# Layer normalizations applied on ScalarE, a new order of work, and a batch loop written out, in an attention and expert kernel

## The diff under test

The lists are new: in SLOT the products PV 2 and PV 3 of the previous slot stand side by side, and EXTRA and DRAIN have another order. The application of all three normalizations moves from VectorE to ScalarE, as scale times x plus bias, so GpSimd also makes the bias, -mean times 1/std, from a negated mean that VectorE writes (steps LN2N0, LN2N1 are new). The multiplication by gamma (X1A) and the addition of the residual (X1B) become one wide pass each on GpSimd, on VectorE for the last batch. The loop over batches 2 to 5 is gone; every step is written out.

```diff
 SLOT = [
-    ("S", 0), ("PVL", 1), ("S", 1), ("U", 0), ("x", 0), ("S", 2), ("U", 1), ("S", 3), ("x", 1), ("PVL", 2),
-    ("SEL", 0), ("M", 0), ("S", 4), ("PVL", 3), ("U", 2), ("OE", 0), ("x", 2), ("x", 3), ("S", 5), ("S", 6), ("U", 3),
-    ("N", 0), ("S", 7), ("SEL", 1), ("S", 8), ("x", 4), ("U", 4), ("S", 9), ("PV", 0), ("U", 5), ("SEL", 2), ("x", 5),
-    ("S", 10), ("SPLIT", 0), ("SEL", 3), ("x", 6),
+    ("S", 0), ("PVL", 1), ("S", 1), ("x", 0), ("U", 0), ("S", 2), ("U", 1), ("x", 1), ("S", 3), ("S", 4),
+    ("M", 0), ("PVL", 2), ("PVL", 3), ("SEL", 0), ("U", 2), ("x", 2), ("OE", 0), ("S", 5), ("x", 3), ("S", 6),
+    ("U", 3), ("SEL", 1), ("S", 7), ("U", 4), ("N", 0), ("x", 4), ("S", 8), ("S", 9), ("PV", 0), ("SEL", 2),
+    ("U", 5), ("x", 5), ("S", 10), ("SEL", 3), ("SPLIT", 0), ("x", 6),
...
+    (1, 1): [("LN2S0", -1)],
+    (1, 2): [("C", -2), ("COPY", -2), ("SCATTER0", -2)],
+    (1, 3): [("STB", 1)],
+    (1, 5): [("LN2S1", -1), ("SCATTER1", -2)],
+    (2, 0): [("LN2C", -1), ("LN1S0", 2), ("LN1S1", 2)],
+    (2, 1): [("SCATTER2", -2)],
+    (2, 2): [("LN2N0", -1)],
+    (2, 3): [("W11", 0), ("SCATTER3", -2), ("LN1C", 2), ("LN2N1", -1), ("X1A", -1)],
     (2, 4): [("LN1N0", 2), ("LN1N1", 2), ("X1B", -1)],
     (2, 5): [("LN3S0", -1)],
-    (2, 6): [("X", 2), ("LN3S1", -1)],
-    (3, 0): [("Q", 2), ("SCATTER4", -2), ("SCATTER5", -2)],
-    (3, 1): [("Q2", 2), ("RELOAD", 0)],
-    (3, 2): [("K", 2), ("W11", 0), ("LN3C", -1), ("STORE1", -1)],
-    (3, 3): [("QOUT", 2), ("SCATTER6", -2)],
-    (3, 4): [("K2", 2), ("SCATTER7", -2)],
-    (3, 5): [("LN3N0", -1), ("LN3N1", -1)],
-    (3, 6): [("V", 1), ("LEFT", -2)],
+    (2, 6): [("X", 2), ("STORE1", -1)],
+    (3, 0): [("LN3S1", -1), ("Q", 2), ("SCATTER4", -2), ("SCATTER5", -2)],
+    (3, 1): [("RELOAD", 0), ("Q2", 2)],
+    (3, 2): [("LN3C", -1), ("QOUT", 2)],
+    (3, 3): [("K", 2)],
+    (3, 4): [("SCATTER6", -2), ("K2", 2)],
+    (3, 5): [("SCATTER7", -2), ("LN3N0", -1), ("LN3N1", -1)],
+    (3, 6): [("LEFT", -2), ("V", 1)],
...
+    ("PVL", 1), ("T", -2), ("PVL", 2), ("PVL", 3), ("OE", 0), ("R", -2), ("XB0", -1), ("N", 0), ("XB1", -1),
+    ("TOP", -2), ("A", -1), ("C", -2), ("COPY", -2), ("SCATTER0", -2), ("PROJ", -1), ("LN2S0", -1), 
+    ("LN2S1", -1), ("SCATTER1", -2), ("LN2C", -1), ("LN2N0", -1), ("SCATTER2", -2), ("SCATTER3", -2), ("LN2N1", -1),
+    ("SCATTER4", -2), ("X1A", -1), ("X1B", -1), ("LN3S0", -1), ("LN3S1", -1), ("SCATTER5", -2), ("LN3C", -1),
+    ("SCATTER6", -2), ("SCATTER7", -2), ("LN3N0", -1), ("LN3N1", -1), ("T", -1), ("R", -1), ("TOP", -1), 
+    ("C", -1), ("SCATTER0", -1), ("STORE1", -1), ("COPY", -1), ("SCATTER1", -1), ("SCATTER2", -1), ("SCATTER3", -1),
+    ("SCATTER4", -1), ("SCATTER5", -1), ("SCATTER6", -1), ("SCATTER7", -1),
...
-            for b in range(-2, 2):
-                step(b, b % 2, has(b))
-            with eng.Fori(1, B // 2 - 1) as i:
-                step(2 * i, 0, lambda k: True)
-                step(2 * i + 1, 1, lambda k: True)
-            for b in range(B - 2, B):
+            for b in range(-2, B):
...
                     elif name in ("LN1C", "LN2C", "LN3C"):
                         n, j = b + k, int(name[2]) - 1
                         pool.wait_ge(s_mv[j], held(pool, 2 * n + 2))
-                        pool.wait_ge(s_x1 if j == 1 else s_norm[j], held(pool, 2 * n if j == 1 else n))
+                        pool.wait_ge(s_norm[j], held(pool, n))
                         pool.tensor_tensor(rstd[:, j, :], veps[:, j, :], neg_half[:, :], ALU.pow).then_inc(s_coef[j], 1)
+                        pool.wait_ge(s_coef[j], held(pool, 2 * n + 1))
+                        pool.tensor_tensor(nmr[:, j, :], nmean[:, j, :], rstd[:, j, :], ALU.mult).then_inc(s_coef[j], 1)
                         if j == 0 and isinstance(n, int) and n == 0:
-                            pool.wait_ge(s_coef[j], 1)
+                            pool.wait_ge(s_coef[j], 2)
...
+                    elif name in ("X1A", "X1B") and isinstance(b, int) and b + k == B - 1:
+                        pass
+                    elif name == "X1A":
+                        n = b + k
+                        pool.wait_ge(s_norm[1], held(pool, n + 1))
+                        pool.tensor_tensor(z[:, :, :], z[:, :, :], gammab[:, None, :].to_broadcast([P, NT, D]), ALU.mult).then_inc(s_x1, 1)
+                    elif name == "X1B":
+                        n = b + k
+                        pool.wait_ge(s_x1, held(pool, 2 * n + 1))
+                        pool.wait_ge(s_xb, held(pool, 2 * n + 2))
+                        pool.wait_ge(s_norm[2], held(pool, n))
+                        pool.wait_ge(s_x1d, held(pool, 16 * n))
+                        pool.tensor_tensor(x1w[:, :, :], z[:, :, :], xr[:, :, :], ALU.add).then_inc(s_x1, 1)
...
+            def norm(j, n, dst, src, half):
+
+                act.wait_ge(s_coef[j], 2 * n + 2)
+                for i in range(2 * half, 2 * half + 2):
+                    last = act.activation(dst[:, i, :], src[:, i, :], ACT.Identity, bias=nmr[:, j, i:i + 1], scale=rstd[:, j, i:i + 1])
+                if half:
+                    last.then_inc(s_norm[j], 1)
...
+                    elif name in ("LN1N0", "LN1N1"):
+                        act.wait_ge(s_xt, due(n))
+                        act.wait_ge(s_xout, due(16 * n))
+                        norm(0, n, xn, xin[(pb + k) % 2], int(name[4]))
+                    elif name in ("LN2N0", "LN2N1"):
+                        norm(1, n, z, z, int(name[4]))
+                    elif name in ("LN3N0", "LN3N1"):
+                        q = (pb + k) % 2
+                        if isinstance(n, int):
+                            act.wait_ge(s_sc[q], due(64 * (n - q)))
+                        norm(2, n, rows[q][0][:, :, 0:D], x1w, int(name[4]))
...
-                        dve.wait_ge(s_x1 if j == 1 else s_norm[j], held(dve, 2 * n if j == 1 else n))
+                        dve.wait_ge(s_coef[j], held(dve, 2 * n))
                         dve.wait_ge(s_stat[j], held(dve, n + 1))
                         for i in range(NT):
                             last = dve.bn_aggr(mv[:, j, i, :], stats[:, j, i, :])
                         last.then_inc(s_mv[j], 1)
                         dve.wait_ge(s_mv[j], held(dve, 2 * n + 1))
-                        dve.tensor_scalar(veps[:, j, :], mv[:, j, :, 1], EPS, None, ALU.add).then_inc(s_mv[j], 1)
+                        dve.tensor_scalar(veps[:, j, :], mv[:, j, :, 1], EPS, None, ALU.add)
+                        dve.tensor_scalar(nmean[:, j, :], mv[:, j, :, 0], -1.0, None, ALU.mult).then_inc(s_mv[j], 1)
...
-                    elif name in ("LN1N0", "LN1N1", "LN3N0", "LN3N1"):
-                        j, half = int(name[2]) - 1, int(name[4])
-                        if j == 0:
-                            src, dst = xin[(pb + k) % 2], xn
-                            dve.wait_ge(s_xt, due(n))
-                            dve.wait_ge(s_xout, due(16 * n))
-                        else:
-                            q = (pb + 1) % 2
-                            src, dst = x1w, rows[q][0]
-                            if isinstance(n, int):
-                                dve.wait_ge(s_sc[q], due(64 * (n - q)))
-                        dve.wait_ge(s_coef[j], n + 1)
-                        for i in range(2 * half, 2 * half + 2):
-                            last = dve.tensor_scalar(dst[:, i, 0:D], src[:, i, :], mv[:, j, i, 0:1], rstd[:, j, i:i + 1], ALU.subtract, ALU.mult)
-                        if half:
-                            last.then_inc(s_norm[j], 1)
-                            if j == 0 and isinstance(n, int) and n == 0:
-                                zero_k(0)
-                    elif name == "X1A":
-                        dve.wait_ge(s_mv[1], 2 * n + 1)
-                        for i in range(NT):
-                            last = dve.scalar_tensor_tensor(out=z[:, i, :], in0=z[:, i, :], scalar=mv[:, 1, i, 0:1], in1=gammab[:, :],
-                                                            op0=ALU.subtract, op1=ALU.mult)
-                        last.then_inc(s_x1, 1)
-                    elif name == "X1B":
-                        dve.wait_ge(s_coef[1], n + 1)
+                    elif name == "X1A" and isinstance(n, int) and n == B - 1:
+                        dve.wait_ge(s_norm[1], n + 1)
+                        dve.tensor_tensor(z[:, :, :], z[:, :, :], gammab[:, None, :].to_broadcast([P, NT, D]), ALU.mult).then_inc(s_x1, 1)
+                    elif name == "X1B" and isinstance(n, int) and n == B - 1:
                         dve.wait_ge(s_x1, 2 * n + 1)
                         dve.wait_ge(s_xb, 2 * n + 2)
-                        dve.wait_ge(s_norm[2], due(n))
-                        dve.wait_ge(s_x1d, due(16 * n))
-                        for i in range(NT):
-                            last = dve.scalar_tensor_tensor(out=x1w[:, i, :], in0=z[:, i, :], scalar=rstd[:, 1, i:i + 1], in1=xr[:, i, :],
```

(35 more changed lines are left out.)

## The program it belongs to

```python
# x: (8, 512, 128) fp32; 16 heads of 8; 16 experts, 2 chosen; hidden 512
def attn(t):                               # t = layernorm(x)
    q, k, v = split(t @ w_qkv)
    attn = softmax(causal(q @ k.T / sqrt(8)))
    y = (attn @ v) @ w_proj + b_proj + t
    return layernorm(y) * ln_gamma + ln_beta
def ffn(t):                                # t = layernorm(x)
    gate = top2(softmax(t @ Wr + br))
    y_e = relu(t @ W1[e] + b1[e]) @ W2[e] + b2[e]
    return sum(gate[e] * y_e)
x = x + attn(layernorm(x))
x = x + ffn(layernorm(x))
```

## The kernel as it stood

| | value |
|---|---|
| median of three runs | 663.69 us |
| profiled execution, its time and its span | 664.13 us, 662.4 us |
| PE, DVE, ACT, POOL busy over the span | 514.6, 497.0, 347.1, 331.5 us |
| granted TensorE clock over the span | 0.945 |
| first maximum reductions (L1020) from 150 to 350 us, eight to a batch | 33 |
| sum z of projection and residual (L1074), first and last of eight | 113.2, 437.5 us |
| PE in the expert stage, 475 to 630 us | 152.44 of 155 us |

### One profiled run, no edit

One profiled execution on the slowest core, in us unless ns is written; L12 is line 12 of the kernel. 1 busy time (PEld: TensorE's weight loads), 2 busy tenths in 40 slices (PEclk: granted clock), 3 DMA queues, 4 the chain that ended last, 5 costly groups with the idle time before them and its releaser, 6 DMA issues.

```text
span 662.4 us, 16934 instructions
## 1 busy us (share of the span) xinstructions
PE 514.6 (78%) x4293; PEld 339.0 (51%) x4326; DVE 497.0 (75%) x1552; ACT 347.1 (52%) x819; POOL 331.5 (50%) x491
## 2 busy tenths in 40 slices
PE   0238999889789789789788898822499999999930
PEld 0014445445345345345344354311399999999930
DVE  4537786988988988989989689475267777777736
ACT  2304766666566566576566566600155565656520
POOL 7102345343674674674574465754144545454543
PEclk9999999999999999999999899955599999999975
DMA  2343533333244244334348330372222222222138
GB/s 62 87 119 82 146 90 97 90 113 96 83 129 100 86 125 102 98 104 109 100 145 219 102 98 10 120 298 76 73 59 65 61 60 67 59 61 64 56 100 280
DMA packets 61936, 67.78 MB, mean 102 GB/s; under 512 B 8402, under 2 KB 52245, under 8 KB 59456
## 3 DMA queue, kind: packets, MB, share of 16 engines
q1 hardware_dynamic: 56128, 58.22, 31.4%
q0 software_dynamic: 4608, 8.47, 3.8%
q10 hardware_dynamic: 1152, 0.53, 0.3%
HBM read 44.63 MB, written 21.12 MB: 99 GB/s over the span
## 4 chain that ended last, share of the span: by engine, by line
PE 48%; DVE 24%; issue 12%; DMA 6%; POOL 5%; ACT 2%; SPq 1%; DVEq 1%; POOLq 0%; ACTq 0%
PE pU L950 10%; PE pS L960 9%; PE pO L802 7%; PE pU L832 6%; PE pS L818 5%; DVE nmax L1020 3%; PE pU L836 2%; PE pM L790 2%; POOL routed_rows L620 2%; DVE nmax L1025 2%; DVE z L1096 2%; DVE stats L1057 2%; PE pM L880 2%; DVE resid L1041 1%; PE pM L941 1%
## 5 line engine op out<-in xcount | busy, mean ns | idle before, releaser
L669 ACT ACTIVATE pr<-pS 128x512 f32<-128x512 f32 (+1 forms) x352 | 188.4, 559 | 98.1 <-PE pS L818 89.6
L832 PE MATMUL pU<-ks,qs 96*128 96x512 bf16 (+3 forms) x512 | 116.5, 308 | 32.2 <-DMA ks<-k_parts 17.8
L633 POOL DMA_INDIRECT result_rows<-yg,ydest x80 | 79.5, 994 | 91.6 <-ACT yg L748 78.8
L592 POOL TENSOR_SCALAR_AFFINE_SELECT pr<-pr 128x512 f32<-128x512 f32 x128 | 81.4, 640 | 77.8 <-ACT pr L669 77.2
L818 PE MATMUL pS<-qs,ks 128*128 128x256 bf16 (+3 forms) x480 | 106.0, 296 | 1.8 <-ACT pr L669 1.7
L1020 DVE TENSOR_REDUCE nmax<-pU 128x2 f32<-128x1024 f32 x64 | 78.3, 1223 | 35.4 <-PE pU L836 32.2
L802 PE MATMUL pO<-pr,va 128*9 128x512 f32 (+3 forms) x1024 | 93.1, 436 | 14.9 <-POOL pr L592 7.5
L832 PEld LDWEIGHTS pU<-ks,qs 96*128 96x128 bf16 x512 | 45.8, 100 | 91.7 <-issue 26.8
L620 POOL DMA_INDIRECT routed_rows<-rows,dest x64 | 63.9, 998 | 48.5 <-DVE res_row L1165 35.1
L960 PE MATMUL pS<-qs,xnT 128*128 x640 | 84.8, 275 | 0.1
L836 PE MATMUL pU<-maskneg,identb 128*128 128x256 bf16 (+1 forms) x320 | 82.4, 258 | 0.0
(11 more groups left out here) (163 smaller groups left out, 817.6 us busy)
## 6 DMA issues: line engine op xcount, KB each, us to landing
ks<-k_parts SPq DMA_DIRECT2D x48, 192.0 KB
qs<-q_parts SPq DMA_DIRECT2D x16, 384.0 KB
xg<-routed_rows SPq DMA_DIRECT2D x80, 65.0 KB, 1.8
w1s<-L_ffn_W SPq DMA_DIRECT2D x4, 1024.0 KB, 6.3
ks<-result_rows SPq DMA_DIRECT2D x8, 512.0 KB, 6.8
q_parts<-parts SPq DMA_DIRECT2D x16, 192.0 KB, 2.8
k_parts<-parts SPq DMA_DIRECT2D x16, 192.0 KB, 2.7
qs<-q_parts SPq DMA_DIRECT2D x16, 192.0 KB
```

Of the source, the lines that this page charges most:

```text
L592: pool.affine_select(out=diag, in_=diag, compare_op=ALU.is_ge, fill=0.0, base=0, pattern=[[0, G], [1, P]], channel_multiplier=-1).then_inc ...
L633: pool.indirect_dma_start(results[:, :], bass.IndirectOffsetOnAxis(ap=ydest[q][:, 0:1], axis=0), yg[q % 2][:, :], None, bounds_check=2 * B ...
L669: act.activation(prob_of[kb][:, h:h + nh, :], pS[:, (g + i) % 2, 0:nh * QN[kb]].rearrange("p (h q) -> p h q", h=nh), ACT.Exp, scale=SCALE) ...
L832: pe.matmul(dst, qs[0:MROW, p1, h, qt * P:(qt + 1) * P], ks[0:MROW, p1, h, 0:(qt + 1) * P], start=start, stop=False, skip_group_check=True)
```

## A guess before measuring

TensorE and VectorE were taken to limit the repeated batches in turn. From 663.7 us, 17.5 came off for the batches and 2.5 was added for the drain, about 648.5 us, between 638 and 660.

## On the chip

New time over old: 0.9605, so faster.

The changed kernel took 638.19 us, the median of four runs (637.56 to 638.70), against 663.84 us for the kernel before (662.63 to 664.01): ratio 0.9605, interval 0.9579 to 0.9631. The profiled execution has a span of 636.9 us.

A forecast was written before the change was run, and what follows sets the result against it.

The forecast's parts named there:

- The term for the batches: Steady batches: TensorE gets back 2.7 of 6.4 us idle time a batch, 17.5 us over some 6.5 batches.
- Where in the batch: Steady batch: VectorE loses four groups of four passes, partly on the path; TensorE regains 2.7 us, about 45.8 us a batch.
- The written-out steps: Loop over batches: writing out its steps priced at nothing, as the batches ahead of it are already written out.
- The drain: Drain: second normalization no longer overlaps its coefficients, four ScalarE passes of 0.402 us in each chain; about 2.5 us more.
- The rival: Every batch: GpSimd's wide and ScalarE's passes delay selections and exponentials, 2.5 us lost; about 668 us; slower overall: chance 0.09.

## Looking back

### Why the prediction missed the size

The time fell, as forecast, but by 25.7 us and not by 15.2: 638.19 us measured against 648.5, at the very edge of the range of 638 to 660 (the ratio of 0.9605, taken from the 663.69 us that the forecast started from, gives 637.5).

**The main cause.** The largest part of the gain is that the normalizations left VectorE. With only that undone the kernel took 651.10 us (ratio to before 0.9816, against 0.9605 for the change); with the lists of before kept, moving them took the ratio from 0.9958 to 0.9763. So it is worth 2.0 to 2.1% of 664 us, 13 to 14 us; the new lists are worth nearly as much, 1.4 to 1.6%, and the written-out steps 0.4 to 1.0%. The prediction's sum, a gain of 17.5 us in the batches less 2.5 us in the drain, was for the normalizations alone. Its total of 15 us came out, but by luck. In the traces of the two kernels that differ in them (lists old, steps written out) the span fell by 14.9 us: 11.6 from the batches, 4.1 from the start-up and 1.0 from the end, less 1.9 on the way to the expert rows. The term for the batches was 5.9 us too large, and a start-up that the forecast did not have filled most of the gap.

**Where in the batch (right for a steady batch, too large for all).** The forecast took 2.7 us of TensorE's idle time off each of 6.5 batches. With the old lists kept, the steady batch went from 48.2 to 45.6 us, 2.6 us. But only four of the seven spans between batch starts gained 2.6 us; two gained 1.8, one lost 0.3, and the last slots behind them lost 2.1. In the steady batch of the full change the third slot fell from 14.3 to 11.6 us. The windows from 240 to 290 us of these two kernels, steps written out alone and then with the normalizations moved as well:

```profile
240.00:290.00 50.00, 44.12 (x388) 23.76 (x385) 45.12 (x123) 31.65 (x64) 30.82 (x49) 1.00 0.39 107
```

```profile
240.00:290.00 50.00, 46.18 (x405) 24.59 (x407) 41.67 (x128) 37.49 (x80) 33.97 (x58) 1.00 0.41 114
```

VectorE falls from 45.12 to 41.67 us in 50, TensorE rises from 44.12 to 46.18: more products in the same time. Over one steady batch VectorE's work fell from 43.7 to 37.5 us.

**Why VectorE's passes were so dear (partly read).** The forecast priced them at the sum of their mean durations, 7.45 us a batch. Passes that follow each other overlap, and by the busy time of the same groups, 25.8 us in four batches, they filled 6.45 us a batch. Nor did it ask why the same 128x128 pass took 0.34 us in one place and 0.66 in another. All 30 stretched ones of 128 ran beside GpSimd and ended 0.05 to 0.17 us after one of its instructions; 17.4 of the 61.3 us of their durations lay beyond the usual 0.343 us a pass. On ScalarE all 96 such passes took 0.48 to 0.50 us. With the two wide passes X1A and X1B put on VectorE instead of GpSimd, 1.4 us a batch, the eight batches took 359.1 us against 359.3. So that much load on VectorE was no longer a limit. Whether the steady batch gained from the load that left or from the stretches that went with it, no run separates.

**The start-up (missed).** The forecast counted only steady batches. The first maximum reduction starts at 38.3 us instead of 42.5, and this comes with the normalizations alone: 38.6 us with the lists old, 42.4 with the normalizations on VectorE. In the kernel before, VectorE's first application and GpSimd's clearing of the padded rows of q, in order of time:

```profile
10.05 1.40 DVE L1004 COPY wq_p<-w_raw 128x128 f32<-128x128 f32 x1 [3.43 <-DMA b1row<-L_ffn_b]
10.24 1.28 DVE L1004 COPY wk_p<-w_raw 128x128 f32<-128x128 f32 x1
...
11.57 4.06 DVE L1088 TENSOR_SCALAR xn<-xin,mv,rstd 128x128 f32<-128x128 f32 x4
```

```profile
7.87 7.10 POOL L606 MEMSET qs<- 64x4096 f32 x2
```

The four passes of xn start at 11.57 us and take 4.06 us: the first two end only at 15.1, just behind GpSimd's two clearings, which end at 14.97. In the kernel after ScalarE makes the same rows, ahead of the copies:

```profile
8.27 1.65 ACT L677 ACTIVATE xn<-xin,nmr,rstd 128x128 f32<-128x128 f32 x4 [2.60 <-POOL nmr L602]
```

They are there at 9.9 us instead of 15.6, and TensorE starts to turn them at 12.14 us instead of 15.88.

**The lists (the step that failed).** The prediction put no term in its sum for the new order of work. With all three lists of before put back in the changed kernel it took 647.64 us, a ratio of 0.9763 against 0.9605: 1.6% of the time before, some 10 us, about as much as the whole 10.3 us that the forecast lacked. With the normalizations on VectorE the new lists took the ratio from 0.9958 to 0.9816, 1.4%. Two places are read, 7.9 of the 10.8 us by which the eight batches are longer with the lists old. In the first two batches TensorE's work is denser: busy 77.1 of 79.1 us, against 77.9 of 82.9. And in the batch that loads the expert weights W1 the kernel before makes TensorE wait for a transfer. Its chain of waits and then TensorE's waits there, 353 to 372 us:

```profile
357.01 0.27 ACT nmT L681
...
357.30 8.93 DMA qs<-nmT
366.23 0.36 issue
```

```profile
PE pO L802 <- DMA qs<-nmT: 3.8, 1, 3.8
```

The row maxima, 12 KB, took 8.93 us to land. They were issued at 357.3 us on the same queue as the second and third of four loads of 1 MB (346.7 and 350.8) and five transfers of q and k between these two; packets of such a load still moved at 363, and the third load landed at 366.1, just ahead of them. TensorE stood 3.84 us and its clock went to 1.2 GHz for 3.4 us. In the new EXTRA the third load goes out 10.3 us ahead of the next maxima instead of 6.5 and has landed 3.3 us before they are issued, and this batch takes 40.8 us against 44.9 with the lists old. (There TensorE waited 2.0 us for the maxima, and its clock fell for 3.4 us as well.) Moving the load alone was not tried. With only SLOT old the wait is gone too, which fits, as the loads hang in EXTRA. But SLOT and EXTRA are one schedule: with SLOT alone put back the kernel took 655.54 us, worse than with all of them old, and the price of a single move, such as PV 2 beside PV 3, was not isolated.

**The written-out steps (priced at nothing, wrong).** The loop put back in the changed kernel gave 644.04 us, a ratio of 0.9705 against 0.9605: about 6.6 us. Alone on the kernel before, writing the steps out gave 0.9958, about 2.8 us (0.9 to 4.6 by its interval). The eight batches shorten by 5.2 and 4.8 us in these two pairs of traces, so the gain there is nearly the same; in the second pair 2.4 us are lost behind them. The argument that the batches ahead of the loop were written out already said nothing on the four inside it. In the chain of waits the issue time, in which an engine waits for nothing that the profile shows, was 21.4% with the loop and 6.7% without. Which instructions of the loop it was stays open.

**The drain (right in sign).** Forecast was 2.5 us more. The stretch from the last copy of attention output to the first expert tile grew by 1.9 us with the normalizations alone, 45.7 to 47.6, and by 4.8 us, 44.1 to 48.9, with the whole change; the written-out steps alone made it 1.6 us longer, and the new lists 1.3.

**The rival (fell).** That GpSimd's wide passes and ScalarE's passes would hold up selections and exponentials was put at 668 us. (Its own terms, 2.5 us lost in each of 6.5 batches and 2.5 in the drain, would give about 682.) TensorE's waits for VectorE, ScalarE and GpSimd in the third slot of a steady batch after, 249.2 to 260.8 us:

```profile
PE pU L862 <- DVE nmax L1051: 1.2, 1, 1.2
PE pS L848 <- ACT pr L691: 1.0, 1, 1.0
PE pU L862 <- DVE nmax L1054: 0.4, 1, 0.4
```

It waits 1.0 us once for an exponential and not at all for GpSimd; the whole slot is 2.7 us shorter than before.

Taken one after the other, the steps written out give 0.4%, then the normalizations 2.0%, then the lists 1.6%. That these come to the 4.0% of the whole change is no check, as they are the steps of one path. The check is another order: the normalizations after the lists give 2.1% and the lists ahead of them 1.4%, nearly the same. The written-out steps depend on the order: 0.4% first, 1.0% last.

### What to carry to other kernels

When a pass has a mean well above its shortest one, look at what its neighbour engine runs at that moment before pricing it: the stretch may be a wait that moves away with the engine. A change of the order of work has to be priced as a change of its own, slot by slot, with the stretches outside the steady state (start-up, large loads, drain) read apart, and two lists that are hung on each other should not be judged one at a time. A transfer of a few KB that TensorE needs is better not issued just behind a large load on the same queue; here this is read from one place in the traces and was not tried alone.

### What the runs showed of the hardware

- VectorE's narrow passes of 128x128 in SBUF, 0.34 us by themselves, ended 0.05 to 0.17 us after a GpSimd instruction beside them in all 30 stretched cases of the kernel before: 0.65 to 0.82 us beside scatters and selections (one 0.52 and one 1.30), and 3.3 and 3.5 us beside a clearing of 64x4096.
- TensorE's granted clock fell to 1.2 GHz for 3.4 us after an idle time of 1.79 us in one place and 3.84 us in another. In the first, the slot took 14.0 us against 12.4 for the same slot without the fall. The idle time of 1.79 us stood alike in five batches of that trace, and the clock fell in two.
- Written-out steps against a loop over pairs of batches shortened a steady batch by 0.8 us of 49.0 and by 1.0 us of 46.2.
